# Adding the experts' outputs to the stored rows by accumulating indirect writes, in place of two arrays that are read back

## The chip, the cores and the metric

One core of one Trainium2 chip runs the whole program. The metric is the device time of one execution in microseconds (us), the median of several runs. Two executions differ by a fraction of a per cent.

## The reference

Two rounds of graph attention and a mixture of experts over 8192 nodes of 128 features, in f32. Only the last step touches the change:

```
x = x + _L1_gnn_ref(_layernorm(x), adj, ...)
x = x + _L1_ffn_ref(_layernorm(x), router_w, w1, w2, w3)

def _L1_ffn_ref(x, router_w, w1, w2, w3):       # 8 experts, hidden width 341
    probs = softmax(x @ router_w.T)
    topk_probs, topk_idx = top_k(probs, 2)      # each node goes to two experts
    topk_probs = topk_probs / (sum(topk_probs) + 1e-09)
    gates = einsum('nk,nke->ne', topk_probs, one_hot(topk_idx))
    h = silu(x @ w1[e].T) * (x @ w3[e].T)       # for every expert e
    return einsum('ne,nec->nc', gates, h @ w2[e].T)
```

Each node's output row is thus its own row plus two weighted expert rows.

## The kernel before

The program is a list of phases; each ends in a barrier of all engines. The stretch that matters begins in `attend_route`. Behind the second attention it normalises the rows (VectorE), scores them, picks two experts for each node, and gives each of the 2 x 8192 (node, choice) pairs a slot in the `slots` array in memory, sorted by expert. A slot holds the normalised row, a number (L2110, L2111: the node's index for the first choice, the index + 8192 for the second) and the gate's weight. Slots that no pair fills carry a number above the bound that the later scatter checks, so that their rows are dropped.

`experts_routed` is the last phase. It walks over 39 tiles of 512 slots, 13 turns of a loop (`Fori`) of three tiles, with three buffers of everything. For a tile:

- SyncE (SP) loads the slots (`SL`, L2373) and the weights of the tile's expert (`WB`, L2377), one tile or more ahead.
- TensorE turns the rows (`turn`, L2412), makes the hidden layer in three parts of 128, 128 and 85 columns (L2419), and the output `YP` (24 small matmuls, L2454).
- ScalarE copies the turned rows (`copy`, L2467) and applies silu (L2463). VectorE gates (L2485), multiplies the output by the weights into `YS` (L2506), and takes numbers and weights of the next tile out of the slots (`meta`, L2490, L2491). `meta` waits for `sent`, by which GpSimd says that a tile three before is done with these buffers.
- GpSimd (POOL) issues four indirect writes of 128 rows of 512 bytes (L2525), each row to row number `to` of the array `y` of 2 x 8192 rows. It then waits until all four have landed (`y_out`, L2527), raises `sent`, and takes the next tile.

The order on each engine is written out by hand, and all synchronisation is by semaphores. When the last tile has landed, SP reads `y` back in four quarters, the first choices into `F` (L2399) and the second ones into `Z` (L2400). VectorE adds both to the node rows `X` (L2515), and SP writes `X` to `out` (L2404).

Of the kernel before, what the change touches and what calls it, by code (L numbers as in the profile page):

```python
# [8 lines left out]
ALU = mybir.AluOpType  # L9
# [9 lines left out]
P = 128  # L19
# [1785 lines left out]
def attend_route(nc, ident, adjT, X, F, row_w, dcol, low, levels, router_w, slots, tiles):  # L1805


    T, D = F.shape[1], F.shape[2]
    N = T * P
    D1 = D + 1  # L1810
    QT = adjT.shape[3] // P
    JB = 8
    C = T // JB
    NQ = T // QT
# [8 lines left out]
    with Phase(nc, "at1") as ph:  # L1823
# [47 lines left out]
        dest_ok, sent, all_sent, rw_in, r_ok, r_out, made, pool_step, count_ok, zeroed = ph.sems(  # L1871
            "dest_ok", "sent", "all_sent", "rw_in", "r_ok", "r_out", "made", "pool_step", "count_ok", "zeroed")
# [16 lines left out]
        with nc.Block() as block:  # L1889
# [147 lines left out]
            def _(dve):  # L2037
# [44 lines left out]
                def route(step, i, q, g):  # L2082
                    b = q * GB + g
                    mean, var, rstd, odd = (small[:, k, :] for k in range(4))
                    Yi = [Y[g][k][:].bitcast(I32) for k in range(2)]
# [22 lines left out]
                    ins.then_inc(y_ok, 1)  # L2108
                    own = ids[:, bass.ds((GB * i + g) * QT, QT)]
                    step.now(nc.vector.tensor_copy(Yi[0][:, :, D], own))  # L2110
                    step.now(nc.vector.tensor_scalar(Yi[1][:, :, D], own, N, None, ALU.add))  # L2111
                    dve.wait_ge(l_ok, b + 1)
                    logit = OUT[:, g, 1, 0:QT * NE].rearrange("p (t e) -> p t e", e=NE)
                    step.now(nc.vector.tensor_reduce(free[:], logit, AX.X, ALU.max))
# [64 lines left out]
                step = LoopSteps(dve, dve_step)  # L2179
# [145 lines left out]
                add(NG, -1, NG - 1, NE - 1)  # L2325


def experts_routed(nc, ident, X, F, hidden, weights, slots, tiles, y, out):

# [3 lines left out]
    T, D = X.shape[1], X.shape[2]  # L2335
    N = T * P
# [3 lines left out]
    QT = 16  # L2340
# [5 lines left out]
    down = 2 * hidden  # L2346
    assert K == B and tiles.shape[2] == B * (NI + 1)
    with Phase(nc, "ex1") as ph:
        Z = ph.sbuf("Z", [P, T, D])
        WB = [ph.sbuf(f"WB{b}", [P, WW]) for b in range(B)]  # L2350
        SL = [ph.sbuf(f"SL{b}", [P, GT, D + 2]) for b in range(B)]
        XS = [ph.sbuf(f"XS{b}", [P, BANK]) for b in range(B)]
# [10 lines left out]
        sl_in = [ph.sem(f"sl_in{b}") for b in range(B)]  # L2363
        wb_in = [ph.sem(f"wb_in{b}") for b in range(B)]
        y_out = [ph.sem(f"y_out{b}") for b in range(B)]
        z_in = [ph.sem(f"z_in{q}") for q in range(NQ)]
        added, sent = ph.sems("added", "sent")
        with nc.Block() as block:
            @block.sync
            def _(sp):  # L2370
                def load(j, b):
                    r = sp.value_load(tiles[0:1, 1, j], min_val=0, max_val=MOST)  # L2372
                    sp.dma_start(SL[b][:], slots[bass.ds(r, BANK), :].rearrange("(p q) c -> p q c", q=GT)).then_inc(sl_in[b], 16)  # L2373

                def fetch(j, b):
                    e = sp.value_load(tiles[0:1, 0, j], min_val=0, max_val=NE - 1)  # L2376
                    sp.dma_start(WB[b][:], weights[bass.ds(e, 1), :, :].rearrange("a p w -> p (a w)")).then_inc(wb_in[b], 16)  # L2377

                for b in range(B):
                    load(slice(b, b + 1), b)  # L2380
                    fetch(slice(b, b + 1), b)
                with sp.Fori(0, NI) as i:
                    for b in range(B):
                        sp.wait_ge(turned, i * B + b + 1)
                        sp.sem_inc(passed, 1)
                        sp.wait_ge(meta_ok, i * B + b + 1)
                        sp.sem_inc(passed, 1)
                        load(bass.ds((i + 1) * B + b, 1), b)
                        sp.wait_ge(y_ok, i * B + b + 1)
                        sp.sem_inc(passed, 1)  # L2390
                        fetch(bass.ds((i + 1) * B + b, 1), b)
                for b in range(B):
                    sp.wait_ge(sl_in[b], 16 * (NI + 1))
                    sp.wait_ge(wb_in[b], 16 * (NI + 1))
                    sp.wait_ge(y_out[b], 64 * NI)
                yv = y.rearrange("(k t p) d -> k p t d", k=2, p=P)
                for q in range(NQ):
                    qs = slice(q * QT, (q + 1) * QT)
                    sp.dma_start(F[:, qs, :], yv[0, :, qs, :]).then_inc(z_in[q], 16)  # L2399
                    sp.dma_start(Z[:, qs, :], yv[1, :, qs, :]).then_inc(z_in[q], 16)  # L2400
                ov = out.rearrange("(t p) d -> p t d", p=P)
                for q in range(NQ):
                    sp.wait_ge(added, 2 * q + 2)
                    sp.dma_start(ov[:, q * QT:(q + 1) * QT, :], X[:, q * QT:(q + 1) * QT, :]).then_inc(x_out, 16)  # L2404
                sp.wait_ge(x_out, 16 * NQ)

            @block.tensor
            def _(pe):
# [49 lines left out]
            @block.scalar  # L2458
            def _(act):
                def silu(u, k):  # L2460
                    o, n = parts[k]
                    act.wait_ge(h_ok, u + 1)
                    nc.scalar.activation(SU[k][0:n, :], HP[0:n, k, 0, :], ACT.Silu).then_inc(silu_ok, 1)  # L2463

                def copy(j, b):
                    act.wait_ge(turned, j + 1)
                    nc.scalar.copy(XS[b][:], TP[:]).then_inc(xs_ok, 1)  # L2467

                act.sem_inc(xs_ok, 1)
                copy(0, 0)  # L2470
                silu(0, 0)
                with act.Fori(0, NI) as i:
                    for b in range(B):
                        j = i * B + b
                        silu(3 * j + 1, 1)
                        copy(j + 1, (b + 1) % B)
                        silu(3 * j + 2, 2)
                        silu(3 * j + 3, 0)

            @block.vector  # L2480
            def _(dve):
                def gated(u, b, k):
                    o, n = parts[k]
                    dve.wait_ge(silu_ok, u + 1)
                    nc.vector.tensor_tensor(HH[b][k][0:n, :], SU[k][0:n, :], HP[0:n, k, 1, :], ALU.mult).then_inc(hid_ok, 1)  # L2485

                def meta(j, b, times):
                    dve.wait_ge(sl_in[b], times)
                    dve.wait_ge(sent, j + 1)
                    nc.vector.tensor_copy(to[b][:], SL[b][:].bitcast(I32)[:, :, D])  # L2490
                    nc.vector.tensor_copy(share[b][:], SL[b][:, :, D + 1]).then_inc(meta_ok, 1)  # L2491

                dve.sem_inc(hid_ok, K)
                dve.sem_inc(ys_ok, 1)
                meta(0, 0, 16)
                gated(0, 0, 0)
                with dve.Fori(0, NI) as i:
                    for b in range(B):
                        j = i * B + b
                        nb = (b + 1) % B  # L2500
                        gated(3 * j + 1, b, 1)
                        gated(3 * j + 2, b, 2)
                        gated(3 * j + 3, nb, 0)
                        dve.wait_ge(y_ok, j + 1)
                        dve.wait_ge(meta_ok, j + 1)
                        nc.vector.tensor_tensor(YS[b][:], YP[:].rearrange("p (q d) -> p q d", q=GT),  # L2506
                                                share[b][:].unsqueeze(2).to_broadcast([P, GT, D]), ALU.mult).then_inc(ys_ok, 1)
                        meta(j + 1, nb, 16 * i + (16 if b + 1 < B else 32))
                for q in range(NQ):
                    xq = X[:, q * QT:(q + 1) * QT, :]  # L2510
                    dve.wait_ge(z_in[q], 32)
                    for k, z in enumerate((F, Z)):
                        if k:
                            dve.wait_ge(added, 2 * q + 1)
                        nc.vector.tensor_tensor(xq, xq, z[:, q * QT:(q + 1) * QT, :], ALU.add).then_inc(added, 1)  # L2515

            @block.gpsimd
            def _(pool):
                pool.sem_inc(sent, B)
                with pool.Fori(0, NI) as i:  # L2520
                    for b in range(B):
                        pool.wait_ge(ys_ok, i * B + b + 2)
                        pool.sem_inc(passed, 1)
                        for q in range(GT):
                            pool.indirect_dma_start(y, bass.IndirectOffsetOnAxis(ap=to[b][:, q:q + 1], axis=0),  # L2525
                                                    YS[b][:, q, :], None, bounds_check=2 * N - 1, oob_is_err=False).then_inc(y_out[b], 16)
                        pool.wait_ge(y_out[b], 64 * i + 64)  # L2527
                        pool.sem_inc(sent, 1)

# [95 lines left out]
def graph_network(nc, x, adj, L0_gnn_W, L0_gnn_a, L0_ffn_W_gat, L0_ffn_att_src, L0_ffn_att_dst, L0_ffn_b_gat,  # L2625
# [12 lines left out]
    def dram(name, shape, dtype=F32):  # L2638
        return nc.dram_tensor(name, shape, dtype).ap()
# [8 lines left out]
    srow = dram("srow", (N + 4 * P, 1))  # L2648
    SLOT_TILES = 2 * N // BANK + NE1 - 1
    slots = dram("slots", (NE1 * (N + BANK) + BANK, D + 2))  # L2650
    y1 = dram("y1", (2 * N, D))
    wts = dram("wts", (NE1, P, 2 * HID1 + len(hidden_parts(HID1)) * D))
    with Phase(nc, "top") as top:
        ident = top.sbuf("ident", [P, P])
# [32 lines left out]
        with Phase(nc, "g1") as ph:  # L2687
# [5 lines left out]
                square = work.sbuf("square", [P, T, D])  # L2693
                project_l1(nc, X, F, square[:], row_w, dcol, low, levels, ident, L1_gnn_W1, L1_gnn_b1, L1_gnn_W2, L1_gnn_Ww, L1_gnn_bw)
            attend_route(nc, ident, adjT, X, F, row_w, dcol, low, levels, L1_ffn_router_w, slots, tiles)
        experts_routed(nc, ident, X, F, HID1, wts, slots, tiles, y1, out)


# [16 lines left out]
```

## Time and profile before

| | |
|---|---|
| median of 3 runs | 4338.56 us (4336.15 to 4340.48) |
| the profiled execution, its own time | 4341.03 us |
| its span in the profile | 4339.4 us |
| TensorE busy in the span | 3051.8 us, 70% |
| VectorE busy | 2690.3 us, 62% |
| ScalarE busy | 1489.7 us, 34% |
| GpSimd busy | 1173.2 us, 27% |
| start of the first matmul of the last phase | 3963.83 us |
| end of the last instruction of VectorE | about 4330.3 us |

Times in the rows are counted from the span's start. The time of an execution is 1.6 us more than its span. The profile page gives busy shares over the whole span; the last phase is less than a tenth of it, so it is read from views that are cut to its stretches.

### The profile page before, as it was taken

How to read it: one execution, taken by the hardware profiler on the slowest of the kernel's cores; microseconds unless marked ns; L12 is line 12 of the kernel's file. 1: busy time of each engine (PE TensorE's matmuls, PEld its weight loads, DVE VectorE, ACT ScalarE, POOL GpSimd, SP SyncE). 2: the span in 40 equal slices, each digit the busy share in tenths (PEclk: the TensorE clock that was granted, in tenths of full speed). 3: DMA queues.
4: the chain of work that ended last, by engine and by line, in shares of the span. 5: the costliest groups of instructions: out<-in, count | busy, mean ns of one | idle time of the engine just before them, and what ended most of it. 6: DMA issues, size and time to landing. Idle time of an engine off the chain costs nothing. (4 is left out here: it accounts for less than half of the span.)

```text
span 4339.4 us, 61197 instructions
## 1 busy us (share of the span) xinstructions
PE 3051.8 (70%) x17422; PEld 1955.8 (45%) x17422; DVE 2690.3 (62%) x5833; ACT 1489.7 (34%) x2300; POOL 1173.2 (27%) x1159
## 2 busy tenths in 40 slices
PE   0000879937999999999973688200449999995995
PEld 0000768835555555555533455100426666663663
DVE  8999878865888888888885222216734444443333
ACT  0000014413777777777751455200111010001221
POOL 0000023006777710000000777760001111113442
PEclk9999998857999999999995899655579999997997
DMA  1000910024878777787742222124123333323446
GB/s 78 0 0 38 398 39 0 0 98 169 288 279 288 284 279 285 273 294 271 288 166 46 61 72 70 41 90 107 56 66 103 110 108 108 110 89 101 126 124 186
DMA packets 261192, 606.64 MB, mean 140 GB/s; under 512 B 73889, under 2 KB 100648, under 8 KB 260206
## 3 DMA queue, kind: packets, MB, share of 16 engines
q1 hardware_dynamic: 178614, 485.53, 33.0%
q10 hardware_dynamic: 47608, 97.21, 5.8%
q0 software_dynamic: 34880, 22.97, 2.4%
q14 instruction: 67, 0.55, 0.0%
q8 instruction: 23, 0.38, 0.0%
HBM read 425.78 MB, written 181.62 MB: 140 GB/s over the span
## 5 line engine op out<-in xcount | busy, mean ns | idle before, releaser
L1654 PE MATMUL at_out<-at_pt,g_H 128*128 128x512 f32 x2048 | 998.1, 610 | 54.3 <-DVE at_turned L1574 46.0
L1496 ACT ACTIVATE at_rl<-at_qrow,at_less,at_steep 128x512 f32<-128x512 f32 x1024 | 746.5, 805 | 9.2 <-DVE at_turned L1574 9.1
L1987 PE MATMUL at_out<-at_parts,at_a 128*128 128x387 bf16 x4096 | 686.3, 328 | 51.9 <-DVE at_parts L2055 51.9
L1581 DVE SCALAR_TENSOR_TENSOR at_pt<-at_rl,at_turned 128x1024 f32<-128x1024 f32 x512 | 608.7, 1217 | 15.7 <-ACT at_rl L1496 15.7
L1987 PEld LDWEIGHTS at_out<-at_parts,at_a 128*128 128x128 fp8e4 x4096 | 399.8, 98 | 325.3 <-issue 54.2
L1574 DVE CAST at_turned<-at_tp 128x1024 uint8<-128x1024 f32 x322 | 393.4, 1222 | 176.1 <-PE at_tp L1645 174.2
L1654 PEld LDWEIGHTS at_out<-at_pt,g_H 128*128 128x128 f32 x2048 | 350.0, 191 | 309.9 <-issue 302.4
L1645 PEld LDWEIGHTS at_tp<-at_identS,at_adj 128*128 128x128 fp8e4 x4128 | 275.8, 98 | 303.1 <-issue 303.1
L821 POOL DMA_INDIRECT rec<-at_part x304 | 380.4, 1251 | 103.8 <-issue 86.5
L981 POOL DMA_INDIRECT runs_GT<-tab,runs_RC x352 | 339.1, 963 | 116.2 <-issue 105.5
L1645 PE MATMUL at_tp<-at_identS,at_adj 128*128 128x128 bf16 x4128 | 317.0, 220 | 8.7 <-DMA at_adj<-in_adj_dram 7.9
L1938 POOL DMA_INDIRECT slots<-at_Y,at_dest x128 | 123.6, 966 | 670.3 <-DVEq L2146 634.2
L1503 ACT CAST at_turned<-at_tp 128x1024 uint8<-128x1024 f32 x192 | 193.8, 1009 | 227.1 <-PE at_tp L1645 227.1
L642 PE MATMUL count_histc<-count_zero 128*128 128x64 bf16 x1 | 0.2, 213 | 337.8 <-DVE count_zero L606 337.8
L759 ACT ACT_TABLE_LOAD x19 | 24.4, 1283 | 616.5 <-PEq L57 614.8
L973 POOL DMA_INDIRECT runs_firstg<-tab,runs_firsti x2 | 2.0, 986 | 853.2 <-DVEq L1000 852.9
L2419 PE MATMUL ex_hp<-ex_XS,ex_WB 128*128 128x512 f32 (+1 forms) x472 | 217.0, 596 | 1.9 <-DMA ex_WB<-wts 1.9
L2525 POOL DMA_INDIRECT y<-ex_YS,ex_to x156 | 151.7, 973 | 201.4 <-DVE ex_YS L2506 157.7
L1036 DVE TENSOR_TENSOR runs_own<-runs_GT,runs_flag 128x64 f32<-128x64 f32 x22 | 6.8, 309 | 315.8 <-DMA runs_GT<-tab,runs_RC 315.8
L2025 ACT ACTIVATE at_small<-at_small 128x4 f32<-128x4 f32 x16 | 3.3, 206 | 520.5 <-DVEq L2099 520.5
L2485 DVE TENSOR_TENSOR ex_HH<-ex_SU,ex_hp 128x512 f32<-128x512 f32 (+1 forms) x118 | 80.9, 686 | 163.0 <-ACT ex_SU L2463 163.0
L1135 PEld LDWEIGHTS runs_yp<-runs_down,runs_HH 128*128 128x128 f32 x1024 | 144.9, 219 | 17.7 <-issue 15.6
(569 smaller groups left out, 4500.5 us busy)
## 6 DMA issues: line engine op xcount, KB each, us to landing
at_adj<-in_adj_dram SPq DMA_DIRECT2D x516, 512.0 KB
adjT<-at_turned ACTq DMA_DIRECT2D x128, 512.0 KB, 5.1
at_a<-adjT SPq DMA_DIRECT2D x128, 512.0 KB, 3.5
runs<-count_clear SPq DMA_DIRECT2D x131, 384.0 KB, 4.3
ex_WB<-wts SPq DMA_DIRECT2D x42, 533.0 KB, 3.6
y<-runs_YS ACTq DMA_DIRECT2D x65, 256.0 KB, 2.0
f_YB<-y SPq DMA_DIRECT2D x16, 1024.0 KB, 9.5
ex_SL<-slots SPq DMA_DIRECT2D x42, 260.0 KB, 3.6
```

The costliest lines, as they stand in the source:

```text
L821: pool.indirect_dma_start(rec, bass.IndirectOffsetOnAxis(ap=part[h][:, c, 2:3], axis=0), part[h][:, c, 0:2], None, bounds_check=LAST, oob_ ...
L981: pool.indirect_dma_start(GT[b][:, c, :], None, tab, bass.IndirectOffsetOnAxis(ap=RC[b][:, c, 1:2], axis=0)).then_inc(gt_in[b], 16)
L1135: ins = nc.tensor.matmul(YP[:, x % 2, q * D:(q + 1) * D], HH[x % 2][k][:, q * P:(q + 1) * P], down[:, x, k, :], start=False, stop=(q == GQ ...
L1496: ins = nc.scalar.activation(RL[v % NBUF][:, k, :], qrow[:], ACT.Relu, bias=less[:], scale=steep[:, u:u + 1])
L1503: nc.scalar.copy(AT[c % NAT][:, 2 * (v % VC):2 * (v % VC) + 2, :], TP[v % 2][:]).then_inc(copied[0], 1)
L1574: nc.vector.tensor_copy(AT[c % NAT][:, 2 * (v % VC):2 * (v % VC) + 2, :], TP[v % 2][:]).then_inc(copied[1], 1)
L1581: nc.vector.scalar_tensor_tensor(out=PT[v % NBUF][:], in0=RL[v % NBUF][:], scalar=1.0, in1=AT[v // VC % NAT][:, 2 * (v % VC):2 * (v % VC) ...
L1645: ins = nc.tensor.matmul(TP[v % 2][:, k, t * P:(t + 1) * P], bits[c % NBUF][:, t, o:o + P, 0], identS[:], start=True, stop=True)
L1654: ins = nc.tensor.matmul(OUT[:], H[:, u, :], PT[v % NBUF][:, k, :], start=(u == 0), stop=(u == T - 1))
L1987: ins = nc.tensor.matmul(OUT[:, g, x, 0:3 * D1], ones[c % NBUF][:, j, x * P:(x + 1) * P], parts[:, u].rearrange("p k d -> p (k d)"), start ...
L2419: ins = nc.tensor.matmul(HP[0:n, k, s, :], WB[b][:, w:w + n], XS[b][:], start=True, stop=True)
L2525: pool.indirect_dma_start(y, bass.IndirectOffsetOnAxis(ap=to[b][:, q:q + 1], axis=0), YS[b][:, q, :], None, bounds_check=2 * N - 1, oob_is ...
```

## The change

The array `y` of two halves goes. The rows of X are written to `out` at the start of the last phase, by four transfers that ScalarE issues before its first copy. GpSimd waits for them, and then its indirect writes go to `out` itself, as writes that add (`compute_op=ALU.add`): memory's row is read, the tile's row is added, and the sum is written. Both choices carry the plain node index, and the bound is 8191. Two rows for the same node never lie in one tile, since a tile has one expert, and GpSimd still waits for each tile's landing before it issues the next. The read-back, the additions and the writing of X at the end are gone.

```diff
-                    step.now(nc.vector.tensor_scalar(Yi[1][:, :, D], own, N, None, ALU.add))
+                    step.now(nc.vector.tensor_copy(Yi[1][:, :, D], Yi[0][:, :, D]))
...
             def _(sp):
...
                     sp.wait_ge(y_out[b], 64 * NI)
-                yv = y.rearrange("(k t p) d -> k p t d", k=2, p=P)
-                for q in range(NQ):
-                    qs = slice(q * QT, (q + 1) * QT)
-                    sp.dma_start(F[:, qs, :], yv[0, :, qs, :]).then_inc(z_in[q], 16)
-                    sp.dma_start(Z[:, qs, :], yv[1, :, qs, :]).then_inc(z_in[q], 16)
-                ov = out.rearrange("(t p) d -> p t d", p=P)
-                for q in range(NQ):
-                    sp.wait_ge(added, 2 * q + 2)
-                    sp.dma_start(ov[:, q * QT:(q + 1) * QT, :], X[:, q * QT:(q + 1) * QT, :]).then_inc(x_out, 16)
-                sp.wait_ge(x_out, 16 * NQ)
...
             def _(act):
...
+                ov = out.rearrange("(t p) d -> p t d", p=P)
+                for q in range(NQ):
+                    act.dma_start(ov[:, q * QT:(q + 1) * QT, :], X[:, q * QT:(q + 1) * QT, :]).then_inc(x_out, 16)
                 act.sem_inc(xs_ok, 1)
                 copy(0, 0)
                 silu(0, 0)
...
             def _(dve):
...
-                for q in range(NQ):
-                    xq = X[:, q * QT:(q + 1) * QT, :]
-                    dve.wait_ge(z_in[q], 32)
-                    for k, z in enumerate((F, Z)):
-                        if k:
-                            dve.wait_ge(added, 2 * q + 1)
-                        nc.vector.tensor_tensor(xq, xq, z[:, q * QT:(q + 1) * QT, :], ALU.add).then_inc(added, 1)
...
             def _(pool):
                 pool.sem_inc(sent, B)
+                pool.wait_ge(x_out, 16 * NQ)
...
-                            pool.indirect_dma_start(y, bass.IndirectOffsetOnAxis(ap=to[b][:, q:q + 1], axis=0),
-                                                    YS[b][:, q, :], None, bounds_check=2 * N - 1, oob_is_err=False).then_inc(y_out[b], 16)
+                            pool.indirect_dma_start(out, bass.IndirectOffsetOnAxis(ap=to[b][:, q:q + 1], axis=0),
+                                                    YS[b][:, q, :], None, bounds_check=N - 1, oob_is_err=False, compute_op=ALU.add).then_inc(y_out[b], 16)
```

The buffer `Z`, the array `y1` and the semaphores `z_in` and `added` go with them.

## Rows read from the trace of the kernel before

**Rows 1.** Stretches: us, busy time of each engine, TensorE's clock, DMA share, GB/s.
```profile
4020.00:4290.00 270.00, 269.79 (x1311) 171.14 (x1308) 94.24 (x196) 73.64 (x130) 127.33 (x131) 1.00 0.41 125
4297.40:4338.40 41.00, 0.00 (x0) 0.00 (x0) 18.33 (x8) 0.00 (x0) 0.00 (x0) 0.50 1.00 307
```
**Rows 2.** Timeline, first and last group of output matmuls of 39: start, us, engine.
```profile
3972.82 2.84 PE L2454 MATMUL ex_yp<-ex_WB,ex_HH 128*128 128x128 f32 x24
...
4286.95 2.84 PE L2454 MATMUL ex_yp<-ex_WB,ex_HH 128*128 128x128 f32 x24
```
**Rows 3.** Chain of waits at the end: start, us, what.
```profile
4295.28 2.08 DMA y<-ex_YS,ex_to
```
**Rows 4.** Timeline of SP at the end: loads back, then the last store.
```profile
4297.51 0.78 SPq L2399 DMA_DIRECT2D top_F<-y  x1
4298.76 1.54 SPq L2400 DMA_DIRECT2D ex_Z<-y  x1
4300.76 2.91 SPq L2399 DMA_DIRECT2D top_F<-y  x1
4304.48 2.18 SPq L2400 DMA_DIRECT2D ex_Z<-y  x1
...
4330.29 2.10 SPq L2404 DMA_DIRECT2D out_dram<-top_X  x1
```
**Rows 5.** Waits of SP at the end: total, times, longest.
```profile
SPq L2368 <- DMA out_dram<-top_X: 6.0, 1, 6.0
```
**Rows 6.** Timeline of the last tile's weighting and of its four indirect writes.
```profile
4289.83 0.69 DVE L2506 TENSOR_TENSOR ex_YS<-ex_yp,ex_share 128x512 f32<-128x512 f32 x1 [1.36 <-PE ex_yp L2454]
4291.45 0.97 POOL L2525 DMA_INDIRECT y<-ex_YS,ex_to  x1 [3.53 <-DVE ex_YS L2506]
4292.73 0.97 POOL L2525 DMA_INDIRECT y<-ex_YS,ex_to  x1 [0.30 <-issue]
4294.01 0.97 POOL L2525 DMA_INDIRECT y<-ex_YS,ex_to  x1 [0.30 <-issue]
4295.28 0.97 POOL L2525 DMA_INDIRECT y<-ex_YS,ex_to  x1 [0.30 <-issue]
```
**Rows 7.** Tile view of `y`: its issues, and their landing.
```profile
L2525 POOL DMA_INDIRECT y<-ex_YS,ex_to x156: 970/972/985, 3977.3 to 4295.3; - x156
DMA to landing us min/median/max: 2.1/2.6/3.8
```
**Rows 8.** GpSimd's DMA queue, 4265 to 4273 and 4282 to 4290: packets, MB, share.
```profile
q0 software_dynamic: 128, 0.26, 9.2%
...
q0 software_dynamic: 128, 0.00, 1.2%
```
**Rows 9.** Timeline where the last phase starts, and the four stores of the end.
```profile
3958.09 0.36 SPq L2373 DMA_DIRECT2D ex_SL<-slots  x1
3959.23 0.35 SPq L2377 DMA_DIRECT2D ex_WB<-wts  x1
3962.00 0.59 ACT L2467 COPY ex_XS<-ex_tp 128x512 f32<-128x512 f32 x1 [36.17 <-PE ex_tp L2412]
3963.83 5.28 PE L2419 MATMUL ex_hp<-ex_XS,ex_WB 128*128 128x512 f32 x8 [1.87 <-DMA ex_WB<-wts]
...
4319.40 13.00 SPq L2404 DMA_DIRECT2D out_dram<-top_X  x4
```
**Rows 10.** Chain of waits where the last phase starts.
```profile
3957.37 0.26 SPq L2372
```
**Rows 11.** Tile view of `gat_RE`, a gather from memory: its landing.
```profile
DMA to landing us min/median/max: 2.2/2.3/7.2
```
**Rows 12.** Tile and line views: other indirect transfers and a direct one of GpSimd.
```profile
L821 POOL DMA_INDIRECT rec<-at_part x304: 967/977/8622, 1004.6 to 1532.0; - x152
L1938 POOL DMA_INDIRECT slots<-at_Y,at_dest x128: 952/959/1084, 3288.0 to 3942.1; - x128
L981 POOL DMA_INDIRECT runs_GT<-tab,runs_RC x352: 940/945/1574, 2393.7 to 2842.6; - x176
L819 POOL DMA_DIRECT2D at_ahead<-plan x19: 573/573/578, 1015.6 to 1520.9; - x19
```
**Rows 13.** Line view of L2111.
```profile
L2111 DVE TENSOR_SCALAR at_Y<-at_ids x16: 170/171/172, 3262.5 to 3921.3; 128x4 int32 x16
```

More of the change, by code:

```diff
@@ L2325, in _, with experts_routed @@
                 add(NG, -1, NG - 1, NE - 1)
-def experts_routed(nc, ident, X, F, hidden, weights, slots, tiles, y, out):
+def experts_routed(nc, ident, X, hidden, weights, slots, tiles, out):
     T, D = X.shape[1], X.shape[2]
@@ L2348, in experts_routed @@
     with Phase(nc, "ex1") as ph:
-        Z = ph.sbuf("Z", [P, T, D])
         WB = [ph.sbuf(f"WB{b}", [P, WW]) for b in range(B)]
@@ L2365, in experts_routed @@
         y_out = [ph.sem(f"y_out{b}") for b in range(B)]
-        z_in = [ph.sem(f"z_in{q}") for q in range(NQ)]
-        added, sent = ph.sems("added", "sent")
+        sent = ph.sem("sent")
         with nc.Block() as block:
@@ L2650, in graph_network @@
     slots = dram("slots", (NE1 * (N + BANK) + BANK, D + 2))
-    y1 = dram("y1", (2 * N, D))
     wts = dram("wts", (NE1, P, 2 * HID1 + len(hidden_parts(HID1)) * D))
@@ L2695, in graph_network @@
             attend_route(nc, ident, adjT, X, F, row_w, dcol, low, levels, L1_ffn_router_w, slots, tiles)
-        experts_routed(nc, ident, X, F, HID1, wts, slots, tiles, y1, out)
+        experts_routed(nc, ident, X, HID1, wts, slots, tiles, out)
 def kernel(**inputs):
```

## The prediction
> **What bounds the kernel now.** I read the page's slices and its chain first: the chain that ended last runs through the last phase alone, so only its stretches were cut out. In the steady loop TensorE is busy 269.79 of 270 us at the full clock [rows 1]: the loop is bound by TensorE and by nothing else. The 39 groups of output matmuls start 38 periods apart, (4286.95 - 3972.82) / 38 = 8.27 us a tile [rows 2]. Behind the loop comes a stretch in which TensorE does nothing and the DMA engines are full, at 307 GB/s [rows 1]: 8 MB read back, 4 MB written. It begins when the last indirect write lands, 4295.28 + 2.08 = 4297.36 [rows 3], and ends when the last store lands: issue from 4330.29 for 2.10, then 6.0 of waiting [rows 4, 5], 4338.4. That is **41.0 us** in which the core does only what the change takes away. About 1 us of closing barrier follows, up to the span of 4339.4, and stays.
>
> GpSimd is the engine to watch. A tile costs it, from the end of the weighting (4289.83 + 0.69 = 4290.52) to its first issue (4291.45), 0.93; then three steps of 1.28 to the fourth issue, 3.83 [rows 6]; then the landing of that one, 2.6 by the median, 2.1 at least and 3.8 at most [rows 7]. Since it waits for the landing before it takes the next tile, its own period is 0.93 + 3.83 + 2.6 = **7.36 us**, 0.91 under TensorE's 8.27. So the indirect writes are hidden, with less than a microsecond a tile to spare.
>
> **The change part by part.**
>
> *The tail.* Eight loads, eight additions and four stores leave the path: -41.0. What is late next is the last tile's landing; the closing barrier follows it directly. The last two tiles hold no valid rows: in the stretch of such a tile GpSimd's queue moved 0.00 MB, against 0.26 for a full one [rows 8]. Their landing therefore adds nothing by accumulating, and stays at about 2.1.
>
> *The stores at the head.* ScalarE issues four stores of 1 MB before its first copy. Before, that copy starts at 3962.00, ends 0.59 later, and TensorE starts its first hidden part at 3963.83, held by the weights [rows 9]; the copy has about 1.1 to spare. From below: four issues of 0.36, what the slots' load costs SP [rows 9], from the phase's first step at 3957.4 [rows 10], are done at 3958.8, before the slots are there, a delay of 0. From above: the four stores at the end took their issuer 13.0 in all [rows 9], and SP's first three tiles' loads, about 2.4 MB, take 7.8 at 307 GB/s on the same engines: 3957.4 + 20.8 = 3978.2, a copy 16.2 late, 15.1 for TensorE. The nearest row is the series of four loads of the same shape that starts on an empty queue: 4297.51 to 4306.66, 9.15 [rows 4]. That ends at 3966.6; the loads that SP issues meanwhile (1.6 MB, 5.2 us at that rate, half of it met here) add 2.6, so 3969.2, a copy 7.2 late and TensorE 6.1 late. I take **+6**, with 0 and 15 as ends. Nothing gives it back later, as TensorE has no idle time in the loop.
>
> *GpSimd's wait for the stores.* All 4.2 MB and SP's 2.4 MB are through after 6.6 / 0.307 = 21.5 us, at 3979, landed by 3981; the first issue, at 3977.3 before [rows 7] and 6 later now, would come at 3983. Queued behind this wait are the first tile's writes; who waits for those is `meta` of the fourth tile, behind the third tile's weighting, some 16 us after the first tile's. Cost 0; if the stores landed 5 us later still, GpSimd would catch up by its spare 0.9 or less a tile, unseen.
>
> *The accumulating write.* No row shows one. It replaces the plain write 156 times, and has two unknowns, the issue on GpSimd and the landing. Landing: empty writes land in 2.1, full ones in 2.6 [rows 7], so moving 128 rows costs 0.5; a gather, which reads memory, lands in 2.3 [rows 11]. With a read of memory ahead of the write I take another 0.5, L = 3.1; from below 2.6; from above 3.8 (the slowest plain write) plus a whole gather's 2.3, 6.1 (a period of 10.86, +96). GpSimd's queue keeps each engine busy (9.2% - 1.2%) of 8 us, 0.64 a tile [rows 8]; doubled, that is room enough. Issue: it takes 0.97 whether the rows have 8 bytes or 520, and 0.945 as a gather [rows 12], so neither the bytes nor the direction counts, and I take 0.97; from above, if all of it were spent on the rows one by one and an accumulate took twice as much for each, 1.94. Period: 0.93 + 3.83 + 3.1 = 7.86, still 0.41 under 8.27: the loop stays TensorE's, **+0**. Cover gone, each microsecond over 8.27 costs 37 us (the tiles that hold rows).
>
> The Trainium skill has a rule that speaks against this (Collectives: The Full Stack, section "The bandwidth ceiling: the fold count and why AG ≠ RS ≠ AR"): an add in the DMA path is slow because it needs two source reads, so two read descriptors for each chunk. For the data alone that would double 0.5, the same L = 3.1 as above. For the descriptors, GPSIMD Engine Reference, section "When to use GPSIMD", says that one core of a pair emits the read descriptors and the other the write descriptors; the reader would then have twice the work. No run here shows either for an accumulate; what it would do is the first rival.
>
> *Numbers.* L2111, 0.171 each [rows 13], becomes a copy of the same four numbers, 16 times under a loop that TensorE binds as well: 0.
>
> *Sum.* The profiled execution took 4341.03. 4341.03 - 41.0 + 6 + 0 = 4306.0. Its own time lies 2.5 over the median of the runs, so the forecast for the median is 4303.5, say **4304**. Its own range: head 0 and no extra landing give 4297.5; head 15 gives 4312.5, with a microsecond or two of landing at the end 4315.
>
> **Rivals.**
>
> *GpSimd's issue becomes the bound (slower).* If building an accumulate's transfers takes longer than a plain write's, four issues a tile lengthen. Twice 0.97: steps of 2.25, three of them 6.74, a landing counted from the issue's start of 3.1 + 0.97 = 4.07, period 0.93 + 6.74 + 4.07 = 11.74, 3.47 over, times 37: +128, a time of 4432. It decides from a period of 8.27 + 35/37 = 9.22, where the gain of 35 is eaten: an issue of 0.97 + (9.22 - 7.86) / 4 = 1.31. For it: the issue is the largest part of the period, and a direct transfer of 128 short rows takes 0.57 against 0.97 [rows 12], so the number of things built per row may count. Against it: four kinds of indirect transfer, all between 0.945 and 0.977. The skill's rule above is what would make it so.
>
> *Slow landing, gain eaten.* Read, add and write one behind the other: L = 2.6 + 2.3 - 0.97 (a second transfer, whose issue is not paid again) = 3.93, with queueing 4.4: period 9.16, 0.89 over, +33, a time of 4337, no change. For it: only one tile is in flight. Against it: 128 rows lie over 16 engines and can overlap.
>
> *The stores only move.* If they cost at the head what they did at the end, 13.0 and contention (15 above), the time is 4313: less gained, the sign the same; it lies in the forecast's range. That the change doesn't do what it says could show as a read of `out` left in the tail; nothing in the diff makes one.
>
> **How the numbers follow.** About 0.2% (8.7 us) is what a measurement of this kernel can tell from no change: faster means under 4330, slower over 4347. Forecast 0.54; a part of the slow landing, 4315 to 4330, 0.06; slow landing up to 4347, 0.10; GpSimd bound or a landing beyond that, over 4347, 0.30, with half of it above 4390. So faster 0.60, same 0.10, slower 0.30. The likeliest case's own range is 4297 to 4315; the range that holds 8 in 10 reaches from 4296 to 4420 on the other side.
>
> **What would show it.** Right: TensorE still busy nearly all of the steady loop at 8.27 a tile; GpSimd idle before each first issue until the weighting; issues of about 0.97; landings near 3.1; four stores of ScalarE at the phase's start that end near 3969, TensorE's first hidden part near 3970; the chain ending in a GpSimd write, with nothing of L2399 to L2515 behind it. Wrong: weightings more than 8.3 apart, `meta` waiting for `sent`, the loop's TensorE idle, or issues over 1.3. A second wrong sign is a first matmul later than 3979.

## The result, and the profile after

The changed kernel takes 4385.54 us (median of 6 runs) against 4339.63: a ratio of 1.0107, with an interval of 1.0094 to 1.0120. It is 46 us slower, where 35 us less had been forecast. The profiled execution took 4384.13 us, its span is 4382.4.

Start with the steady loop. Stretch of 270 us of the changed kernel, columns as in [rows 1]:

```profile
4020.00:4290.00 270.00, 242.60 (x1086) 151.93 (x1084) 74.64 (x162) 61.94 (x110) 163.89 (x106) 0.97 0.53 104
```

In the kernel before, TensorE was busy for 269.79 us of it and ran 1311 matmuls [rows 1]; now it idles for 27 us and runs 1086. GpSimd is the one whose busy time grew, from 127 to 164. So GpSimd's work is no longer hidden behind TensorE's. The waits of the stretch from 3985 to 4290 say which one holds the others:

```profile
DVE ex_to L2481 <- POOLq L2513: 126.9, 26, 6.1
```

(The figures are the total in us, the number of waits and the longest one.) L2513 is GpSimd's `sent`, L2481 the first copy of `meta`. The first few tiles use up the three buffers; from 4034 on VectorE's copy of the next numbers waits for GpSimd in every tile, 4.9 us in the mean and up to 6.1. Behind it in VectorE's program stand the next gatings, and TensorE's output matmuls wait for those.

One period in the chain of waits, from the last issue of one tile to the last of the next (start, us, what):

```profile
4121.71 3.26 DMA out_dram<-ex_YS,ex_to
...
4124.99 0.02 POOLq L2513
...
4126.06 0.33 POOL out_dram L2510
...
4127.91 1.55 POOL out_dram L2510
...
4129.76 1.55 POOL out_dram L2510
...
4131.61 3.26 DMA out_dram<-ex_YS,ex_to
```

The fourth issue starts at 4121.71 and lands at 4124.97; 1.09 later the next tile's first issue starts; three steps of 1.85 lead to the next fourth one. TensorE is not in it. The issues and their landing, by the tile view of `out`, and the first issue and the whole last tile in the timeline:

```profile
L2510 POOL DMA_INDIRECT out_dram<-ex_YS,ex_to x156: 1547/1547/1617, 3984.3 to 4374.5; - x156
DMA to landing us min/median/max: 2.7/3.3/5.1
```

```profile
3984.32 1.62 POOL L2510 DMA_INDIRECT out_dram<-ex_YS,ex_to  x1 [41.87 <-DVE ex_YS L2497]
...
4368.99 1.55 POOL L2510 DMA_INDIRECT out_dram<-ex_YS,ex_to  x1 [2.23 <-issue]
4370.84 1.55 POOL L2510 DMA_INDIRECT out_dram<-ex_YS,ex_to  x1 [0.30 <-issue]
4372.69 1.55 POOL L2510 DMA_INDIRECT out_dram<-ex_YS,ex_to  x1 [0.30 <-issue]
4374.54 1.55 POOL L2510 DMA_INDIRECT out_dram<-ex_YS,ex_to  x1 [0.31 <-issue]
```

An issue that adds takes 1.547, where the plain one took 0.972 [rows 7]. The median landing rose from 2.6 [rows 7] to 3.3. Tiles start (4368.99 - 3984.32) / 38 = 10.12 us apart, against 8.27.

The head of the last phase, ScalarE and then TensorE in the timeline, answers to [rows 9]:

```profile
3956.66 13.44 ACTq L2459 DMA_DIRECT2D out_dram<-top_X  x4
3970.21 0.58 ACT L2455 COPY ex_XS<-ex_tp 128x512 f32<-128x512 f32 x1 [45.00 <-issue]
...
3970.90 2.05 PE L2407 MATMUL ex_hp<-ex_XS,ex_WB 128*128 128x512 f32 x2 [6.77 <-ACT ex_XS L2455]
```

The four stores hold ScalarE for 13.4 us, and TensorE's first hidden part starts at 3970.90 in place of 3963.83. And the closing, by the line view of the last barrier (ns min/median/max, first and last start):

```profile
L2366 POOLq DRAIN  x1: 4142/4142/4142, 4377.5 to 4377.5; - x1
```

The last landing is at 4377.3, but the span ends at 4382.4, not 1 us later. GpSimd's drain at the end of its program takes 4.14. In the kernel before the same drain is there too, hidden behind the read-back:

```profile
L2368 POOLq DRAIN  x1: 3987/3987/3987, 4297.6 to 4297.6; - x1
```

The balance of the two spans: the first issue of the last phase comes 7.0 later (3984.32 against 3977.3). From there to the first issue of the last tile it takes 384.67 against 314.17, +70.5. That tile itself, from its first issue to its landing, takes 8.3 against 5.9, +2.4. From landing to the end of the span it takes 5.1 against 42.0, -36.9. The sum is +43.0, the difference of the spans (4382.4 - 4339.4).

### The profile page after: what moved, and what is told of

The parts are those of the page before. It is cut to its first block and busy times, and to the rows that moved or that the text cites. A ratio compares the mean times of both kernels' runs of the same rounds, so it can differ in the third digit from the quotient of the medians.

```text
span 4382.4 us, 61173 instructions
## 1 busy us (share of the span) xinstructions
PE 3071.7 (70%) x17422; PEld 1963.8 (45%) x17422; DVE 2668.6 (61%) x5825; ACT 1489.1 (34%) x2300; POOL 1253.5 (29%) x1159
## 5 line engine op out<-in xcount | busy, mean ns | idle before, releaser
L2510 POOL DMA_INDIRECT out_dram<-ex_YS,ex_to x156 | 241.5, 1548 | 192.1 <-issue 150.2
L2451 ACT ACTIVATE ex_SU<-ex_hp 128x512 f32<-128x512 f32 (+1 forms) x118 | 70.3, 595 | 288.2 <-PE ex_hp L2407 288.2
L2442 PE MATMUL ex_yp<-ex_WB,ex_HH 128*128 128x128 f32 x936 | 131.6, 288 | 34.8 <-DVE ex_HH L2476 30.7
```

The source lines that it names most:

```text
L2442: ins = nc.tensor.matmul(YP[:, q * D:(q + 1) * D], HH[b][k][0:n, q * P:(q + 1) * P], WB[b][0:n, down + k * D:down + (k + 1) * D], start=(k ...
L2510: pool.indirect_dma_start(out, bass.IndirectOffsetOnAxis(ap=to[b][:, q:q + 1], axis=0), YS[b][:, q, :], None, bounds_check=N - 1, oob_is_e ...
```

## Experiments

Each edit is against the changed kernel unless it says otherwise.

**e1, plain writes.** Everything else of the change stays, only the adding goes.

```diff
-                                                    YS[b][:, q, :], None, bounds_check=N - 1, oob_is_err=False, compute_op=ALU.add).then_inc(y_out[b], 16)
+                                                    YS[b][:, q, :], None, bounds_check=N - 1, oob_is_err=False).then_inc(y_out[b], 16)
```

> The changed kernel with plain indirect writes into the output in place of adding ones (so the sum is left out: of a node's three rows one survives). Theory A (the adding write alone is what went wrong: its issue takes 1.55 in place of 0.97 and its landing 3.3 in place of 2.6, which makes GpSimd's period 10.1 a tile): issues of 0.97 again, tiles 8.27 apart, TensorE busy all through the loop, 72 to 73 us less than the changed kernel's 4384: 4311, that is 0.994 of the kernel before. Theory B (the loop is slow for another cause that came with the change, such as the stores at the head or the output array's place in memory): tiles stay over 9 apart and the time over 4345.

Measured: 4311.25 us, ratio 0.9934 (0.9917 to 0.9950). Its steady loop:

```profile
4020.00:4290.00 270.00, 270.00 (x1312) 171.47 (x1311) 94.86 (x197) 73.29 (x130) 126.21 (x130) 1.00 0.41 125
```

Its tile view of `out`:

```profile
L2510 POOL DMA_INDIRECT out_dram<-ex_YS,ex_to x156: 969/971/985, 3984.4 to 4302.4; - x156
DMA to landing us min/median/max: 2.1/2.6/3.9
```

TensorE is busy all through, issue and landing are those of before, and the array that the rows go to makes no difference. Theory B falls: the adding alone slows the loop. This kernel is also the forecast in all its other terms. It is 7 us over the 4304; the head, which costs 1 to 2 more than the 6 taken, and the drain, 4 more, account for 5 to 6 of them.

**e2, a late wait.** The adding stays; only the place of the wait for landing changes.

```diff
...
-                        for q in range(GT):
-                            pool.indirect_dma_start(out, ...)
-                        pool.wait_ge(y_out[b], 64 * i + 64)
-                        pool.sem_inc(sent, 1)
...
+                    scatter(b, range(0, 2))
+                    pool.wait_ge(y_out[(b - 1) % B], landed)
+                    pool.sem_inc(sent, 1)
+                    scatter(b, range(2, GT))
...
```

`scatter` issues the writes of the quarters named, `b` is the tile's buffer, and `y_out[(b - 1) % B]` belongs to the tile before. The first tile is issued ahead of the loop, and the last one is awaited behind it. Rows of two tiles are then in flight together. At the border of two experts they differ because the one ends with late nodes and the other starts with early ones, which needs experts of more than one tile (here 8 experts share 37 tiles with rows).

> The changed kernel, adding writes as they are, but GpSimd waits for a tile's landing only after two of the next tile's four issues (within an expert the slots are in order of the nodes, so the rows in flight together are different ones). Theory A (period = restart + four steps + landing, one behind the other): landing leaves the sum, four steps of 1.85 and a restart of about 0.6 are 8.0, under TensorE's 8.27, so the loop is TensorE's again, 70 us less than the changed kernel: about 4314. Theory C (memory or the DMA engines cannot do adding writes faster): landings grow with two tiles in flight, tiles stay 9 or more apart, 4340 or more.

Measured: 4314.54 us, ratio 0.9940 (0.9923 to 0.9956). Steady loop, and two lines of the tile view:

```profile
4020.00:4290.00 270.00, 270.00 (x1312) 171.40 (x1311) 94.29 (x196) 73.59 (x130) 202.69 (x132) 1.00 0.66 126
```

```profile
L2507 POOL DMA_INDIRECT out_dram<-ex_YS,ex_to x156: 1547/1547/1617, 3985.5 to 4305.2; - x156
DMA to landing us min/median/max: 2.7/3.4/5.1
```

The issue is as dear and the landing as long as in the changed kernel, and yet TensorE binds the loop again. So nothing that the adding writes use was at its limit: it was the sum of four issues and a landing, one behind the other, that had grown over 8.27. Theory C falls.

**e3, two plain writes and two that add.**

```diff
-... oob_is_err=False, compute_op=ALU.add).then_inc(y_out[b], 16)
+... oob_is_err=False, **({'compute_op': ALU.add} if q >= 2 else {})).then_inc(y_out[b], 16)
```

> The changed kernel with the first two of each tile's four writes plain and the last two adding (the sum is left out for half of the rows). Theory A: two steps fall from 1.85 to 1.28, period 10.12 - 1.15 = 8.97, 44 us less: about 4340. If the landing alone made the period, which ends with an adding write here too, it would stay at about 10.1 and 4384.

Measured: 4355.66 us in one run, between e1 and the changed kernel, but 16 over the 4340 expected. First issue of the first tile, and the last tile:

```profile
3986.19 0.98 POOL L2510 DMA_INDIRECT out_dram<-ex_YS,ex_to  x1 [43.18 <-DVE ex_YS L2497]
...
4343.29 1.02 POOL L2510 DMA_INDIRECT out_dram<-ex_YS,ex_to  x1 [2.26 <-issue]
...
4347.78 1.55 POOL L2510 DMA_INDIRECT out_dram<-ex_YS,ex_to  x1 [0.30 <-issue]
```

The period is (4343.29 - 3986.19) / 38 = 9.40, not 8.97. The steps behave as expected: 4.49 from first to fourth issue, against 5.55. But the gap from a fourth issue to the next first one is 9.40 - 4.49 = 4.91, where the changed kernel has 10.12 - 5.55 = 4.57. e8 and e9 are for that part.

**e5, a price list.** Behind the loop, series of 16 indirect writes into an array of their own, of rows of X.

```diff
...
+                for n in (128, 64, 32):
+                    for op in ({}, {"compute_op": ALU.add}):
+                        for q in range(QT):
+                            pool.indirect_dma_start(scratch, bass.IndirectOffsetOnAxis(ap=pidx[0:n, q:q + 1], axis=0),
+                                                    X[0:n, q, :], None, bounds_check=N - 1, oob_is_err=False, **op).then_inc(p_out, 16)
+                        done += 16 * QT
+                        pool.wait_ge(p_out, done)
```

> The changed kernel with a price list behind the loop: six series of 16 indirect writes into an array of their own, plain and adding, of 128, 64 and 32 rows, nothing else running. Theory A1 (the extra of an adding write is built row by row): the extra 0.58 at 128 rows becomes 0.29 at 64 and 0.15 at 32. Theory A2 (a fixed extra): 0.58 at each size. Theory C (the issue is held by full queues behind it): with nothing else on the DMA engines the first issues of a series cost as much as plain ones, 0.97 at 128 rows, and only later ones more.

Measured in one run, an issue from the end of each series in the timeline, in the order plain and adding for 128, 64 and 32 rows; the line between the first two is the first adding one:

```profile
4416.11 0.97 POOL L2526 DMA_INDIRECT scratch<-top_X,ex_pidx  x1 [0.30 <-issue]
4419.11 1.58 POOL L2526 DMA_INDIRECT scratch<-top_X,ex_pidx  x1 [2.03 <-DMA scratch<-top_X,ex_pidx]
...
4447.04 1.55 POOL L2526 DMA_INDIRECT scratch<-top_X,ex_pidx  x1 [0.30 <-issue]
...
4469.25 0.91 POOL L2526 DMA_INDIRECT scratch<-top_X,ex_pidx  x1 [0.30 <-issue]
...
4497.97 1.42 POOL L2526 DMA_INDIRECT scratch<-top_X,ex_pidx  x1 [0.30 <-issue]
...
4519.37 0.87 POOL L2526 DMA_INDIRECT scratch<-top_X,ex_pidx  x1 [0.31 <-issue]
...
4543.91 1.33 POOL L2526 DMA_INDIRECT scratch<-top_X,ex_pidx  x1 [0.31 <-issue]
```

The extra is 0.58, 0.51 and 0.46. From 128 rows to 32 it falls by a fifth, not to a quarter: nearly all of it is a fixed charge of an issue that adds (close to A2), with 0.12 us for 96 rows on top. Full queues (C) are not it, since the first one on idle engines costs 1.58.

**e4, the head alone.** On the kernel before: the four stores of X ahead of ScalarE's first copy, in addition to those at the end.

```diff
...
             def _(act):
...
+                for q in range(NQ):
+                    act.dma_start(ov[:, q * QT:(q + 1) * QT, :], X[:, q * QT:(q + 1) * QT, :]).then_inc(x_first, 16)
                 act.sem_inc(xs_ok, 1)
```

> The kernel before, with the four stores of X that ScalarE issues ahead of its first copy added (the right rows are written over them at the end, as before). Theory A (the stores hold ScalarE and with it TensorE's first hidden part by some 7 us, and nothing gives it back): first hidden part near 3970.9 in place of 3963.8, 7 us more than the kernel before, ratio about 1.0016. Rival: the delay is absorbed (by the weights' loads or by loads running ahead), ratio 1.000.

Measured: 4349.35 us against 4340.83, ratio 1.0020 (1.0011 to 1.0029): 8.5 us, whose interval holds the 7 that was expected. Nothing absorbs it. TensorE's first hidden part in its timeline:

```profile
3970.08 6.62 PE L2420 MATMUL ex_hp<-ex_XS,ex_WB 128*128 128x512 f32 x8 [6.63 <-ACT ex_XS L2468]
```

It starts 6.25 later than in [rows 9], and the same eight matmuls take 6.62 us in place of 5.28: TensorE's granted clock is 0.50, the lower of its levels (1.2 GHz), from 3970 to 3976, against a mean of 0.68 from 3963.8 to 3969 in the kernel before. Both together are 7.6. What makes the clock rise later in this execution stays open: the changed kernel's eight matmuls come behind as long an idle time (6.77 against 6.63 us) and took 5.24.

**e6, a version that beats both.** e2's late wait, and the stores at the end of ScalarE's program in the phase before.

```diff
...
                 nested(act, level_start, body)
+                ov = out.rearrange("(t p) d -> p t d", p=P)
+                for q in range(4):
+                    act.dma_start(ov[:, q * T // 4:(q + 1) * T // 4, :], X[:, q * T // 4:(q + 1) * T // 4, :]).then_inc(x_first, 16)
+                act.wait_ge(x_first, 64)
...
```

`nested(act, level_start, body)` is the end of ScalarE's program in `attend_route`.

> The changed kernel with the late wait of e2, and with the four stores moved from the head of the last phase to the end of ScalarE's program in the phase before, behind its last score, where ScalarE is idle for 30 us while GpSimd still scatters the slots. Theory A: TensorE's first hidden part goes back to about 3964, the loop stays at 8.27 a tile, and the time is 7 us under e2's: 4307 to 4308, ratio 0.992 to the kernel before. Rival: the stores, 4 MB at 300 GB/s, lengthen the last scatter of the slots and the clearing stores behind it, which end that phase, by as much as they save: 4312 or more.

Measured: 4305.97 us, ratio 0.9921 (0.9907 to 0.9934) to the kernel before. Each against its own runs of the kernel before, e6 gains 34.9 and e2 27.0, so the move is worth 7.9. ScalarE's stores and TensorE's first hidden part in the timeline:

```profile
3923.47 9.65 ACTq L2038 DMA_DIRECT2D out_dram<-top_X  x4
...
3961.52 5.10 PE L2412 MATMUL ex_hp<-ex_XS,ex_WB 128*128 128x512 f32 x8 [1.67 <-DMA ex_WB<-wts]
```

The stores end at 3933, long before the phase does, and the first hidden part is held by the weights' load again, as in [rows 9]. The rival falls.

**e8 and e9, small weight loads.** The loads of weights inside the loop are cut to 64 of 1066 columns, in the changed kernel (e8) and in e3's (e9).

```diff
...
-                        fetch(bass.ds((i + 1) * B + b, 1), b)
+                        fetch(bass.ds((i + 1) * B + b, 1), b, 64)
```

> The changed kernel, whose weight loads inside the loop are cut from 533 KB to 32 KB (64 of 1066 columns, so later experts work with stale weights). From the last issue of a tile to the first of the next it takes 4.56 us in the mean (3.8 to 5.8), of which 1.1 is restart and the rest the landing. Theory A1 (landings are long where they meet the 533 KB loads on the same DMA engines): the gap falls to about 4.0, the spread narrows, the period falls from 10.12 to 9.55 and the time by about 22 us to 4362. Theory A2 (the landing is the adding write's own): gap 4.56, period 10.1, time 4384.

> The kernel of e3 (first two writes of a tile plain, last two adding) with the same small weight loads. Its gap was 4.89 where 4.56 had been expected. Theory A1 (collisions with the weight loads, which come more often as the period nears the loop's own): the gap falls to about 4.0, as in the kernel with four adding writes, and the period from 9.40 to 8.5, some 33 us less: about 4322. Theory A2 (mixing plain and adding writes makes the landing longer): the gap stays about 0.3 over that of the kernel with four adding writes.

Measured, one run each: 4379.2 and 4335.64 us. First issues of the first and of the last tile, e8 and then e9:

```profile
3984.84 1.62 POOL L2510 DMA_INDIRECT out_dram<-ex_YS,ex_to  x1 [41.49 <-DVE ex_YS L2497]
...
4364.17 1.55 POOL L2510 DMA_INDIRECT out_dram<-ex_YS,ex_to  x1 [2.22 <-issue]
```

```profile
3982.74 0.98 POOL L2510 DMA_INDIRECT out_dram<-ex_YS,ex_to  x1 [41.49 <-DVE ex_YS L2497]
...
4323.27 1.02 POOL L2510 DMA_INDIRECT out_dram<-ex_YS,ex_to  x1 [2.26 <-issue]
```

The periods are 9.98 and 8.96, and with the steps (5.56, and 4.50) taken off the gaps are 4.42 and 4.46. Both kinds of tile now have nearly the same gap, so mixing plain and adding writes lengthens nothing, and what e3 had more came with the weight loads, which its landings meet. Theory A1 gave 4.0 for both gaps. That was wrong: about 4.4, a landing of 3.3 and a restart of 1.1, is the adding write's own, and the loads add 0.15 in the changed kernel and 0.45 in e3.

## Why the prediction was wrong

**The step that failed** is the adding write's issue: "neither the bytes nor the direction counts, and I take 0.97". It measured 1.547. The four kinds of indirect transfer in [rows 7, 12] all copy; that they agree says nothing of one that adds, and no row did. They agree by their medians only: one of them has issues of up to 8.6 us. Put into the forecast's own sum, where it counts in three steps and in the landing, the measured issue gives 7.86 + 4 x 0.58 = 10.18 us a tile, against 10.12 measured. The bound from above, 1.94, held it, and the rival "GpSimd's issue becomes the bound" named the mechanism and a turning point of 1.31 for the issue. It was rated 0.30 together with slow landings, and should have led: a period with 0.91 to spare [rows 2, 6, 7], 0.41 by the forecast's own landing, stood against four issues of unknown price in each tile, so 0.10 more for each would have used it up.

By its terms:

- *Period:* forecast 0.93 + 3.83 + 3.1 = 7.86; measured 1.09 + 5.55 + 3.48 = 10.12, where the landing's 3.48 is the mean that is left over. The three steps are 1.72 of the 2.26 that were missing, the landing 0.38, the restart 0.16.
- *Landing:* forecast 3.1, measured 3.3 by the median. It counts from the issue's start, so the longer issue accounts for 0.58 of the 0.7 by which it lies over the plain write's 2.6. That 3.1 came near is luck: its 0.5 stood for reading memory, and beyond the issue only 0.12 was added. The 3.93 to 4.4 of the rival of a read, add and write one behind the other was not measured.
- *Price over 8.27:* forecast 37 us for each microsecond, for the tiles that hold rows. The 70.5 are 38 periods of 1.85 more, as the period is their mean; the tiles without rows pay too, since their issues also take 1.55.
- *The rival's mechanism:* right in kind, too large in size (twice 0.97, 4432). Its picture, a price for what is built per row, does not fit e5: the extra is mostly a fixed one.
- *Head:* forecast +6, measured 7 to 8.5 (7.0 in the two profiles, 8.5 by e4, of which 1.3 is the slower clock). The value from the series of loads was nearer than either end.
- *GpSimd's wait for the stores:* forecast 0. The first issue comes 7.0 later, as TensorE does. Right, and e1 with the same wait keeps 8.27 from then on.
- *Tail:* forecast -41.0 with an unchanged closing of 1 us; measured -36.9 to the end of the span. That "the closing barrier follows it directly" was wrong by 4.1: GpSimd's drain, 3.99 us long and hidden behind the read-back before, is late next. The last tile itself was forecast at no extra, with a landing of 2.1; it took 2.4 more, 1.72 for its steps and the rest for a landing of 2.7.
- *Numbers of the second choice:* 0, and the last phase does not start later for it: its first load of slots starts at 3957.36, against 3958.09 in [rows 9].

The Trainium skill's rule (Collectives: The Full Stack, "The bandwidth ceiling: the fold count and why AG ≠ RS ≠ AR"), two source reads for an add, speaks against this change, and the change cost 46 us; no row here shows the reads themselves. The prediction's estimate, worked out from that rule and from the Trainium skill's GPSIMD Engine Reference ("When to use GPSIMD": one core of a pair emits the read descriptors), was that the reader has twice the work. If that work goes by the rows, it does not fit e5's numbers: from 128 rows to 32 the extra would have fallen to a quarter, and it fell by a fifth. Why an adding issue has a fixed price stays open.

## What to carry to other kernels

Where an engine issues, waits for its own transfers to land, and then issues again, add up its whole period and compare it with the loop's before touching it: here 0.9 us of 8.27 were free, and each of four issues that add took 0.58. The cure need not be a cheaper operation: waiting for a transfer half a tile later brought the loop back to 8.27, with issue and landing as long as before. And when a long tail is removed, look in the rows of the closing barrier for what ended behind it unseen, such as another engine's drain.

## What the runs showed of the hardware that was not expected

- An indirect write that adds costs GpSimd 1.55, 1.42 and 1.33 us for 128, 64 and 32 rows of 512 bytes, against 0.97, 0.91 and 0.87 for a plain one: both are mostly a fixed price.
- It also takes more of the DMA engines. GpSimd's queue over the whole loop, before (3976 to 4300) and after (3983 to 4382), and then over the last tile, which holds no rows (4369 to 4379 in the changed kernel):

```profile
q0 software_dynamic: 4992, 8.41, 7.5%
...
q0 software_dynamic: 22464, 8.43, 22.5%
...
q0 software_dynamic: 576, 0.00, 2.9%
```

  For the same data each of the 156 issues has 144 packets in place of 32, and a tile keeps each engine busy for 2.3 us (22.5% of 399 us, over 39 tiles) in place of 0.62, where the forecast had doubled 0.64. A tile without rows has the same 4 x 144 packets and the same issues of 1.55.
- GpSimd's drain at the end of the last phase takes 3.99 us where all its writes are plain (before, e1), 4.14 to 4.15 where all of them add (changed kernel, e2), 2.51 in e3 and e9, which mix them, and 8.56 behind e5's series; what sets it stays open.
